# Two attention output stages: reciprocals and head scaling by groups of four tiles

**Profile.** One profiled execution on the slowest core, in us unless ns is written; L12 is line 12 of the kernel. 1 busy time (PEld: TensorE's weight loads), 2 busy tenths in 40 slices (PEclk: granted clock), 3 DMA queues, 4 the chain that ended last, 5 costly groups with the idle time before them and its releaser, 6 DMA issues. The chain is left out here.

```text
span 2108.2 us, 43018 instructions
## 1 busy us (share of the span) xinstructions
PE 1887.1 (90%) x15254; PEld 1171.8 (56%) x15254; DVE 1434.9 (68%) x3231; ACT 1044.2 (50%) x1456; POOL 490.7 (23%) x439
## 2 busy tenths in 40 slices
PE   5799999989579999999998975999977999579999
PEld 3454545466224444444445544777755989557776
DVE  5477777664377888888845456788856554667787
ACT  2488888743404655655675334333445431523333
POOL 1100000002300000000000020566646215036666
PEclk9899999999858999999999996999988999779999
DMA  4300000000232242233300010000000000000000
GB/s 118 85 23 18 20 22 15 10 1 1 79 54 45 44 57 47 42 56 48 52 17 2 1 43 1 1 1 1 1 12 1 1 1 2 1 1 11 11 11 11
DMA packets 47417, 51.10 MB, mean 24 GB/s; under 512 B 12284, under 2 KB 30860, under 8 KB 47252
## 3 DMA queue, kind: packets, MB, share of 16 engines
q1 hardware_dynamic: 44336, 47.31, 11.5%
q10 hardware_dynamic: 2964, 2.28, 0.4%
HBM read 37.63 MB, written 11.93 MB: 24 GB/s over the span
## 5 line engine op out<-in xcount | busy, mean ns | idle before, releaser
L1329 ACT ACTIVATE attn2s_Pr<-attn2s_scores 128x1024 f32<-128x1024 f32 x288 | 282.4, 1022 | 177.7 <-PE attn2s_scores L1217 120.2
L1896 POOL TENSOR_TENSOR X<-X,moe_part 128x512 f32<-128x512 f32 x252 | 320.0, 1270 | 213.8 <-DVE moe_part L1848 213.5
L1371 DVE TENSOR_REDUCE attn2s_top<-attn2s_rows 128x1 f32<-128x512 f32 (+3 forms) x640 | 298.3, 525 | 54.4 <-PE attn2s_rows L1236 52.9
L1761 PEld LDWEIGHTS moe_y<-experts_w2T,moe_glu 128*128 128x128 f32 x2048 | 268.0, 192 | 120.7 <-issue 117.6
L749 ACT ACTIVATE attn0s_Pr<-attn0s_scores 128x1024 f32<-128x1024 f32 x288 | 277.6, 1024 | 42.3 <-PE attn0s_scores L682 36.8
L1816 ACT ACTIVATE moe_glu<-moe_limited 128x512 f32<-128x512 f32 x256 | 160.9, 629 | 263.5 <-DVE moe_limited L1839 263.5
L1752 PE MATMUL moe_h<-XnT,experts_w1T 128*128 128x512 f32 x512 | 267.0, 604 | 22.5 <-PEq L54 22.5
L1761 PE MATMUL moe_y<-experts_w2T,moe_glu 128*128 128x128 f32 x2048 | 269.2, 275 | 0.0
L1839 DVE TENSOR_SCALAR moe_limited<-moe_h,experts_b 128x512 f32<-128x512 f32 x256 | 192.1, 750 | 65.2 <-PE moe_h L1752 64.3
L682 PE MATMUL attn0s_scores<-attn_Q,attn_K 32*128 32x128 f32 (+3 forms) x2304 | 193.9, 410 | 12.3 <-ACTq L738 9.9
L1848 DVE TENSOR_TENSOR moe_part<-moe_y,routes 128x512 f32<-128x512 f32 x256 | 176.9, 691 | 33.4 <-PE moe_y L1761 0.8
(11 more groups left out here) (360 smaller groups left out, 2620.6 us busy)
## 6 DMA issues: line engine op xcount, KB each, us to landing
attn2s_Qm<-attn_qc SPq DMA_DIRECT2D x144, 64.0 KB
attn2s_Q<-attn_qc SPq DMA_DIRECT2D x144, 64.0 KB
attn_Q<-attn_q SPq DMA_DIRECT2D x64, 48.0 KB
attn_qc<-attn2p_parts SPq DMA_DIRECT2D x8, 384.0 KB
attn2s_Km<-attn_kc SPq DMA_DIRECT2D x144, 16.0 KB
attn2s_K<-attn_kc SPq DMA_DIRECT2D x144, 16.0 KB
X<-in_L_attn_a_x_dram SPq DMA_DIRECT2D x8, 256.0 KB, 4.3
attn_q<-attn0p_outq SPq DMA_DIRECT2D x8, 256.0 KB
```

Source lines behind the costliest of these rows:

```text
L1329: act.activation(Pr[:, (NB * u + i) % NPR, 2 * h:2 * h + 2, :], scores[:, h, :, :], ACT.Exp, scale=scale).then_inc(s_exp, 1)
L1371: ins = dve.reduce_max(top[:, j, qb, kb // 4 + 1:kb // 4 + 2], rows[:, c % NR, at:end], AX_X)
L1761: mm = pe.matmul(y[:, n % RING, i, :], glu[:, n % RING, i * P:(i + 1) * P], EX.w2T[:, e, :], start=True, stop=True)
L1896: pool.tensor_tensor(xt, xt, part[:, n % RING, :, :], ALU.add).then_inc(s_sum, 1)
```

**Old kernel.**

| what | before |
|---|---|
| time, median of 3 | 2116.15 us |
| profiled execution: its time, its span | 2110.06 us, 2108.2 us |
| busy share of the span: TensorE, VectorE, ScalarE, GpSimd | 90%, 68%, 50%, 23% |
| first output stage, turning of heads | 416.9 to 447.5 us of the span |
| the same, busy: TensorE, VectorE, ScalarE | 28.04, 23.38, 13.54 us of 30.6 |
| its end, the tail of the norm alone | 447.5 to about 458 us |
| second output stage, turning of heads | 1124.0 to 1154.6 us |
| the same, busy: TensorE, VectorE, ScalarE | 28.03, 23.38, 13.55 us of 30.6 |

**Computes.**

```python
weights = jax.nn.softmax(scores / jnp.sqrt(jnp.float32(d_qk)), axis=-1)
attn = jnp.einsum('bhqk,bhkd->bhqd', weights, V)
attn = attn.transpose(0, 2, 1, 3).reshape(B, S, N_HEADS * D_H)
return attn @ W_O
...
def _layernorm(x, axis=-1, eps=1e-05):
    m = jnp.mean(x, axis=axis, keepdims=True)
    v = jnp.var(x, axis=axis, keepdims=True)
    return (x - m) / jnp.sqrt(v + eps)
```

**Change tried.**

`project_out` handles the turned heads by group: one group of 16 turns fills four banks, one reciprocal is taken over 64 denominators of the group, and four scaling instructions follow, with one semaphore count for the group instead of one for a tile. TensorE starts the turns of a group only when the whole group before is scaled. The norm tail has one PSUM bank instead of two. The order on TensorE is now: turn back group g-1, turn group g, turn the norm tail's group g-5, multiply group g-1. On VectorE it is: reciprocals of group g, reciprocal and shift of the tail's group g-3, scaling of group g, and then the addition and the statistics of group g-2.

```diff
-        NH = 3
-        rec = st.sb("rec", [P, NH, H])
+        rec = st.sb("rec", [P, 2, GT, H])
-        p_h = st.ps("p_h", [P, NH, HG, P])
+        p_h = st.ps("p_h", [P, GT, HG, P])
-        tail = NormTail(st, X, XnT, C, 2)
+        tail = NormTail(st, X, XnT, C, 1)
...
-            def turn(t):
-                if t >= NH:
-                    pe.wait_ge(s_heads, t - NH + 1)
-                for hg in range(HG):
-                    o = OT[:, (t // TB) * HG + hg, (t % TB) * P:(t % TB + 1) * P]
-                    mm = pe.transpose(p_h[:, t % NH, hg, :], o, C["ident"][:, :])
+            def turn(g):
+                if g:
+                    pe.wait_ge(s_heads, g)
+                for i in range(GT):
+                    t = g * GT + i
+                    for hg in range(HG):
+                        o = OT[:, (t // TB) * HG + hg, (t % TB) * P:(t % TB + 1) * P]
+                        mm = pe.transpose(p_h[:, i, hg, :], o, C["ident"][:, :])
                 mm.then_inc(s_turn, 1)
 
             def turn_back(g):
-                pe.wait_ge(s_heads, g * GT + GT)
+                pe.wait_ge(s_heads, g + 1)
...
             for g in range(NG + 5):
-                for i in range(GT):
-                    if i == 2 and g >= 5:
-                        tail.turn(pe, g - 5)
-                    if g < NG:
-                        turn(g * GT + i)
-                    if i == 1 and 1 <= g <= NG:
-                        turn_back(g - 1)
-                    if i == 3 and 1 <= g <= NG:
-                        if g == 1:
-                            pe.wait_ge(s_w, 16)
-                        product(g - 1)
+                if 1 <= g <= NG:
+                    turn_back(g - 1)
+                if g < NG:
+                    turn(g)
+                if g >= 5:
+                    tail.turn(pe, g - 5)
+                if 1 <= g <= NG:
+                    if g == 1:
+                        pe.wait_ge(s_w, 16)
+                    product(g - 1)
...
-            def invert(t):
-                dve.wait_ge(s_turn, t + 1)
-                if t >= NH:
-                    dve.wait_ge(s_heads, t - NH + 1)
-                dve.reciprocal(rec[:, t % NH, :], of_heads(t)[:, :, DH]).then_inc(s_rec, 1)
-
-            def divide(t):
-                g = t // GT
-                if g >= 2 and t % GT == 0:
+            of_heads = p_h[:, :, :, :].rearrange("p t g (j e) -> p t (g j) e", e=32)
+
+            def invert(g):
+                dve.wait_ge(s_turn, g + 1)
+                dve.reciprocal(rec[:, g % 2, :, :], of_heads[:, :, :, DH]).then_inc(s_rec, 1)
+
+            def divide(g):
+                if g >= 2:
                     dve.wait_ge(s_back, g - 1)
-                dve.wait_ge(s_rec, t + 1)
-                dve.tensor_tensor(heads[:, g % 2, t % GT, :, :], of_heads(t)[:, :, 0:DH],
-                                  spread(rec[:, t % NH, :], DH), ALU.mult).then_inc(s_heads, 1)
+                dve.wait_ge(s_rec, g + 1)
+                for i in range(GT):
+                    ins = dve.tensor_tensor(heads[:, g % 2, i, :, :], of_heads[:, i, :, 0:DH],
+                                            spread(rec[:, g % 2, i, :], DH), ALU.mult)
+                ins.then_inc(s_heads, 1)
...
-            invert(0)
-            for t in range(NT):
-                if t + 1 < NT:
-                    invert(t + 1)
-                divide(t)
-                if t % GT == 1 and t // GT >= 2:
-                    add(t // GT - 2)
-                if t % GT == 3 and t // GT >= 2:
-                    dve.wait_ge(s_res, t // GT - 1)
-                    tail.stats(dve, t // GT - 2)
-                    tail.shift(dve, t // GT - 2)
-                if t % GT == 1 and t // GT >= 3:
-                    tail.invert(dve, t // GT - 3)
-                    tail.prepare(dve, t // GT - 3)
+            for g in range(NG):
+                invert(g)
+                if g >= 3:
+                    tail.invert(dve, g - 3)
+                    tail.prepare(dve, g - 3)
+                divide(g)
+                if g >= 2:
+                    add(g - 2)
+                    dve.wait_ge(s_res, g - 1)
+                    tail.stats(dve, g - 2)
+                    tail.shift(dve, g - 2)
```

More of the change, by code:

```diff
@@ L885, in _ @@
         def _(dve):
-            def of_heads(t):
-                return p_h[:, t % NH, :, :].rearrange("p g (j e) -> p (g j) e", e=32)
-            def invert(t):
-                dve.wait_ge(s_turn, t + 1)
-                if t >= NH:
-                    dve.wait_ge(s_heads, t - NH + 1)
-                dve.reciprocal(rec[:, t % NH, :], of_heads(t)[:, :, DH]).then_inc(s_rec, 1)
-            def divide(t):
-                g = t // GT
-                if g >= 2 and t % GT == 0:
-                    dve.wait_ge(s_back, g - 1)
-                dve.wait_ge(s_rec, t + 1)
-                dve.tensor_tensor(heads[:, g % 2, t % GT, :, :], of_heads(t)[:, :, 0:DH],
-                                  spread(rec[:, t % NH, :], DH), ALU.mult).then_inc(s_heads, 1)
+            of_heads = p_h[:, :, :, :].rearrange("p t g (j e) -> p t (g j) e", e=32)
[4 more added lines that the diff above has]
+                if g >= 2:
+                    dve.wait_ge(s_back, g - 1)
+                dve.wait_ge(s_rec, g + 1)
[3 more added lines that the diff above has]
+                ins.then_inc(s_heads, 1)
             def add(g):
```

**Estimate beforehand.** Full groups were taken as bound by ScalarE's root, near 4.19 us each. Five groups in two stages gave -1 to +3 us, the tail's bank 0.4 us a stage, summed as about +1: 2117 us, range 2110 to 2123.

**After the run.** New time over old: 1.0037, so close to no change.

The changed kernel takes 2123.94 us (median of 7 runs, 2120.7 to 2126.24), the kernel before 2115.9 us (7 runs). The ratio is 1.0037 with a 95% interval of 1.0026 to 1.0048: slower by 7.8 us (5.5 to 10.2). The profiled execution of the changed kernel took 2123.94 us with a span of 2122.1 us. Only stretches that repeat can be compared between them.

What follows compares the result with a forecast made beforehand.

Steps and rivals of the forecast that it cites:

- the five full groups and two stages: Output stages: each full group changes by 0.1 us less to 0.3 us more, in all -1 to +3 us.
- loop through ScalarE: Full groups: turn back to root 2.95 us, tail's reciprocal and shift 0.35, four scalings 0.7 to 0.9; 4.0 to 4.2 us, stays.
- The sentence on the other side: All eight groups: turns, reciprocals, scalings strictly serial, 4.6 us each; 13 us more, 2129 us; slower by over 0.3%: chance 0.14.
- The single bank of the norm tail: End of each output stage: the tail's last turns and copies stand in a row, some 0.4 us a stage.
- the rival loop through TensorE's turns: Full groups: turn back 0.66, sixteen turns 2.3, larger reciprocal about 0.3, scaling 0.8; about 4.1 us; no chance of its own.

**Why the prediction was wrong.**

It said 2117 us within 2110 to 2123 and most likely no change; the kernel is 7.8 us slower (5.5 to 10.2), at 2123.94 us.

**The main cause** is lost overlap in the two output stages, 2.68 us in each, 5.4 us in all. Of each 2.68 us, 1.48 us are lost in the first three groups, 0.30 us in the last one and 1.04 us at the end of the stage, in the norm tail's single bank; the full groups between give some 0.1 us back. Reciprocals and scaling used to run while TensorE turned the next tile. Now a reciprocal of 0.56 us and four scalings of 0.89 us together stand behind all sixteen turns of a group. With reciprocals and scaling by tile put back alone (and the tail's reciprocal back between the tiles), on the same banks and with the same order on TensorE, the stage took 40.57 us instead of 45.09. With the new banks alone and no grouping it took 42.28 us, as little as before (42.41).

**The step that failed is the one that took a full group's change, -0.1 to +0.3 us, times "the five full groups and two stages".** This sum left out the first three groups, which have no norm tail and so no loop through ScalarE. There the old kernel needed 3.43 us a group, not 4.19, and the serial way through turns, reciprocal and scaling, which the prediction had itself put at 4.1 us, took 3.97 and 4.05: the third turn back comes 1.48 us later, 3.0 us in two stages. The sentence on the other side mentioned "the early groups' lost overlap", and the sum didn't. The last group was left out too: in the old kernel it took 3.89 us, because no tile of a next group stood ahead of its last scaling; the grouped one took 4.19 us, since its four scalings still stand behind the tail's reciprocal. That is 0.30 us more.

**The single bank of the norm tail was undersized**: 0.4 us a stage was forecast, 1.04 us measured (9.84 instead of 8.80 us from the last turn of the heads back to the last turn of the tail). With one bank turn, copy, turn, copy stand in a row, and the last two turns ran at a granted clock of 0.50, 1.09 us for four. With the last three groups put into the heads' free banks, the end took 8.79 us. What the prediction didn't credit is the fourth bank for the heads: with the banks alone a full group took 4.01 us instead of 4.19, which pays for the end. The grouped kernel has the same fourth bank and stayed at 4.19.

**The pace of the full groups was right, with its mechanism.** The prediction named a loop through ScalarE's root, put it at 4.0 to 4.2 us and said that it stays. It did: turn back to the tail's reciprocal took 2.95 us before and after, and the four scalings behind it brought the group to 4.19 us again. That this is the old figure to the hundredth is luck, since before it was two reciprocals, two scalings and a short wait for a turn that filled the same 1.24 us. By tile, with two scalings behind the tail's reciprocal, the group took 3.89 us. In the rival loop through TensorE's turns two terms were wrong and nearly cancelled: the reciprocal of a group was put at about 0.3 us and took 0.558, and the sixteen turns took 1.91 us, not 2.3. The mean of 0.145 us counted the latency at the end of every short row of turns (before, four took 0.60 us and eight 1.04). That loop alone gave 4.10 us, in the one group where the root came early.

Two sums of the prediction don't come out as written. With -1 to +3 us and twice 0.4 us the middle is +1.8 us, not about +1. And eight groups at 4.6 us lose 0.4 us each against 4.19, or 1.2 against 3.43, which makes 11 us in two stages, not 13.

**Some 2.4 us (0 to 5) lie outside the stages**, and no sum over the stages could hold them. They decide how the miss looks: 5.4 us from the stages alone would have given about 2121 us, inside the range and less than 0.3% from before. Stage time and whole time don't go one to one in this kernel: by tile the stages were 3.4 us shorter and the kernel no faster (+0.4 us); the same kernel with 3.7 us of idle time put back, so that the stages had their old length, took no longer (-0.2 us). So the order of the turns costs no more than some 2 us there, if anything. The granted clock goes with it: the kernel by tile had a mean granted clock of 0.9343, the kernel before 0.9379, and in the old kernel's own runs each 0.001 less went with 1.1 us more. That is an estimated 4 us, as much as the kernel by tile lost outside its stages; for the changed kernel (0.9366) it is an estimated 1.4 us. The traces show one place where such time can go: the projection ahead of the second attention crosses a change of the granted clock. In the trace of before two of its matmuls over 512 columns took 1.10 us from 545.63 us on, at a granted clock of 1.00; in the changed kernel the same step ran at 0.50. The timeline of the changed kernel there:

```profile
549.50 2.05 PE L1030 MATMUL attn2p_p_q<-XnT,attn2p_wide 128*128 128x512 f32 x2
551.49 1.88 PE L1033 MATMUL attn2p_p_k<-XnT,attn2p_wide 128*8 128x512 f32 x2
```

From the product of that projection's weights to the attention's first weighted sum it is 110.1 us in the changed kernel (542.8 to 652.9) and 106.5 us in the trace of before (539.3 to 645.8). But the trace of before is the odd one: the traces of the six other kernels, the ones with shorter stages too, show 2 to 5 us more than it there. The Trainium skill, "TensorE: Matmul & The Clock Gate", Part 1, says that the same kernel shows different numbers of matmuls at the low clock from run to run, by the phase at its start. This case agrees as far as runs of one kernel spread over 10 us (2110.33 to 2120.05 in 35 runs) at mean granted clocks of 0.934 to 0.943; the phase itself no run here shows. Whether standing later makes the low stretches longer on average stays open: idle time alone gave 1.2 us beyond itself, behind one stage and behind both, and the interval is wider than that.

**What to carry to other kernels.**

Larger instructions save an engine's time only, and here hardly that: VectorE was busy 30.36 us of the stage instead of 30.47. When the engine waits inside its loop anyway, they lengthen the way from the first input to the last output. In the full groups, ask which wait comes last and what stands behind it: four scalings behind the root kept the group at 4.19 us, two brought it to 3.89. Walk a stage's start and end by themselves, because the pace of the full groups says nothing about them; against the kernel before they made up all of the loss in the stage. And for a change of a few us in a kernel that crosses the clock's changes, read the stage in the trace: the whole time may swallow a gain or add to a loss.

**What was not expected of the hardware.**

- A reciprocal costs by the number far more than other VectorE work: 16 numbers in 256 ns, 64 in 558 ns, 6.3 ns for each further one, while a scaling of 128 numbers took 229 ns in all. That is not the spread-out reading from PSUM: in the trace of before, reciprocals of 4 and 32 neighbouring numbers in SBUF took 170 and 353 ns, 6.5 ns for each further one. So the price could be read ahead of the change. One for four saves 4 x 256 - 558 = 0.47 us of listed time, not 0.77, and less on the engine, where small ones overlap with their neighbours. The Trainium skill, "VectorE: DVE Perf Modes", "First, the fixed hardware budget", says that the reciprocal is an iterated divide in the engine's pipeline; the trace agrees that it is dear by the number.
- Four scalings in a row took 0.89 us and are listed at 281 ns each, so one starts every 0.20 us; between reciprocals the same instruction is listed at 228 ns. A listed duration is not the step from one to the next.
- A wait that the profile names need not be the one that sets the pace. In the full groups of the changed kernel VectorE waits 0.37 us for the turns and, by the profile, not at all for ScalarE's root; yet the tail's reciprocal starts 0.03 to 0.04 us behind the root's end each time, and the group takes 4.19 us. Where the root came early the same wait for the turns stood there, and the group took 4.10 us.
- The same sixteen turns took 1.94 us at the head of one output stage, at a granted clock of 1.00, and 3.26 us at the head of the other, at 0.56 in the mean. The timeline of the changed kernel's second stage:

```profile
1132.05 3.26 PE L831 MATMUL attn2o_p_h<-c_ident,attn_OT 128*128 128x128 f32 x16 [1.47 <-PEq L54]
...
1137.37 1.91 PE L831 MATMUL attn2o_p_h<-c_ident,attn_OT 128*128 128x128 f32 x16
```
